# Cross-attention with a low-rank FFN: engine orders rewritten, four weight units in quarters, scores ahead of values

## What was changed

Transfers: x is loaded first, ahead of the context; q 1 and q 2 now come in quarters, as k 0 and q 0 did already, and v 0 comes in halves. The mask follows q 2's quarters.

TensorE's list: k 1 is projected in one piece, and the scores of pairs 1, 2 and 3 stand ahead of the values products of pairs 0, 1 and 2. The transposition of pair 3's probabilities stands ahead of output 4 and its values product between the halves of output 4.

VectorE's list: normalisation stands right behind the masking for pairs 1 and 2, and the additions for q 3 and q 7 go to GpSimd, so that VectorE does only that of q 1. ScalarE's list: the eight exponentials of a pair stand together, and the high parts are made at other places. The semaphore of the exponentials now counts once for each pair.

```diff
--- before.py
+++ after.py
@@ -42,8 +42,9 @@
 PROJECTIONS = [u for u in UNITS if u[0] != "o"]
 CHUNKS = 4
 
-BY_CHUNKS = 2
-SLICED = {"q": 1, "k": 1, "v": 0, "o": 0}
+BY_CHUNKS = 4
+BY_HALVES = 5
+SLICED = {"q": 3, "k": 1, "v": 0, "o": 0}
 
 
 SPLIT_UNITS = [u for u in UNITS if u[0] in "vo"]
@@ -59,7 +60,7 @@
 
 ROPES = [u for u in UNITS if u[0] in "qk"]
 NTH_ROPE = {u: n for n, u in enumerate(ROPES)}
-TURNED_BY_VECTOR = [("q", 1), ("q", 3), ("q", 7)]
+TURNED_BY_VECTOR = [("q", 1)]
 TURNED_BY_POOL = [u for u in ROPES if u not in TURNED_BY_VECTOR]
 
 
@@ -135,6 +136,7 @@
 
         raw_in = [sem(f"raw_in{i}") for i in range(RAW)]
         chunk_in = [[sem(f"chunk_in{n}_{c}") for c in range(CHUNKS)] for n in range(BY_CHUNKS)]
+        half_in = [sem(f"half_in{i}") for i in range(2)]
         x_in, c_in, mask_in, rope_in = (sem(n) for n in ("x_in", "c_in", "mask_in", "rope_in"))
         u1_in, v1_in, u2_in, v2_in, b1_in, b2_in = (sem(n + "_in") for n in ("u1", "v1", "u2", "v2", "b1", "b2"))
         out_st = sem("out_st")
@@ -170,7 +172,9 @@
 
             if AT[u] < BY_CHUNKS:
                 return chunk_in[AT[u]][c], 16
-            return raw_in[slot(u)], 16 * (AT[u] // RAW + (slot(u) >= BY_CHUNKS))
+            if AT[u] < BY_HALVES:
+                return half_in[c // 2], 16
+            return raw_in[slot(u)], 16 * (AT[u] // RAW + (slot(u) >= BY_HALVES))
 
         def multiplied(u):
 
@@ -221,15 +225,16 @@
 
         @block.sync
         def _(sp):
+            sp.dma_start(x[:], t["x"]).then_inc(x_in, 16)
             sp.dma_start(cf[:], t["ctxT"]).then_inc(c_in, 16)
             for n in range(BY_CHUNKS):
                 u, g = UNITS[n]
                 for c in range(CHUNKS):
                     sp.dma_start(raw[:, n, c], t["w" + u + "_chunks"][g, c]).then_inc(chunk_in[n][c], 16)
-                    if (n, c) == (0, 0):
-                        sp.dma_start(x[:], t["x"]).then_inc(x_in, 16)
             sp.dma_start(mask_raw[:], t["mask"]).then_inc(mask_in, 16)
-            for n in range(BY_CHUNKS, len(UNITS)):
+            for i in range(2):
+                sp.dma_start(raw[:, BY_CHUNKS, 2 * i:2 * i + 2], t["wv"][0, :, 2 * i:2 * i + 2]).then_inc(half_in[i], 16)
+            for n in range(BY_HALVES, len(UNITS)):
                 u, g = UNITS[n]
                 if n >= RAW:
 
@@ -348,15 +353,17 @@
                 act.wait_ge(*multiplied(("v", i)))
                 copy(v[:, i * E:(i + 1) * E], bank_of(("v", i))).then_inc(v_ok, 1)
 
-            def exp(j, gl):
+            def exp(j):
                 act.wait_ge(sm_max, j + 1)
                 if j:
                     act.wait_ge(tp_full, j)
-                for p in range(2):
-                    for b in range(B):
-                        c = slice(b * S, (b + 1) * S)
-                        ins = nc.scalar.activation(probs[:, p, gl, c], sm[:, p, gl, c], ACT.Exp,
-                                                   bias=rmax[:, p, gl, b:b + 1], accum_out=rsum[:, p, gl, b:b + 1])
+                for gl in range(2):
+                    for p in range(2):
+                        for b in range(B):
+                            c = slice(b * S, (b + 1) * S)
+                            ins = nc.scalar.activation(probs[:, p, gl, c], sm[:, p, gl, c], ACT.Exp,
+                                                       bias=rmax[:, p, gl, b:b + 1],
+                                                       accum_out=rsum[:, p, gl, b:b + 1])
                 ins.then_inc(sm_exp, 1)
 
             def probs_by_keys(j):
@@ -379,35 +386,28 @@
             tables_by_place()
             keys_across(0)
             high(2)
-            exp(0, 0)
             values(0)
-            exp(0, 1)
+            exp(0)
             probs_by_keys(0)
-            keys_across(1)
+            exp(1)
             heads_high(0)
             high(2)
-            exp(1, 0)
-            exp(1, 1)
-            high(2)
+            keys_across(1)
             probs_by_keys(1)
+            high(4)
             values(1)
-            high(2)
+            exp(2)
             heads_high(1)
             high(2)
-            exp(2, 0)
-            exp(2, 1)
+            probs_by_keys(2)
+            high(4)
+            heads_high(2)
+            exp(3)
             high(2)
-            probs_by_keys(2)
-            high(1)
-            heads_high(2)
-            high(1)
-            exp(3, 0)
-            exp(3, 1)
-            high(1)
             probs_by_keys(3)
-            high(1)
+            high(2)
             heads_high(3)
-            high(4)
+            high(2)
             act.wait_ge(ucol_full, 1)
             nc.scalar.activation(ucol[:], UB[:, 0:RANK], ACT.Copy, scale=1.0 / E).then_inc(ucol_ok, 1)
 
@@ -493,7 +493,7 @@
                     dve.wait_ge(mask_ok, 1)
                     dve.wait_ge(fill_ok, 1)
                 else:
-                    dve.wait_ge(sm_exp, 2 * j)
+                    dve.wait_ge(sm_exp, j)
                 dve.wait_ge(s_full, j + 1)
                 nc.vector.copy_predicated(sm[:].rearrange("p h g c -> p h (g c)"),
                                           mask8[:].rearrange("p (h g) c -> p h (g c)", h=2),
@@ -503,7 +503,7 @@
                                      negate=True).then_inc(sm_max, 1)
 
             def normalise(j):
-                dve.wait_ge(sm_exp, 2 * j + 2)
+                dve.wait_ge(sm_exp, j + 1)
                 nc.vector.reciprocal(rinv[:], rsum[:]).then_inc(sm_inv, 1)
                 dve.wait_ge(sm_inv, j + 1)
                 cols = probs[:].rearrange("p h g (b k) -> p (h g b) k", k=S)
@@ -525,37 +525,34 @@
             rope_products(("q", 0))
             rope_products(("q", 1))
             rotate(("q", 1))
+            rope_products(("q", 2))
             low(2)
             masked(0)
-            rope_products(("q", 2))
+            rope_products(("q", 3))
             normalise(0)
-            rope_products(("q", 3))
-            rotate(("q", 3))
             rope_products(("k", 1))
+            masked(1)
+            normalise(1)
+            rope_products(("q", 4))
             heads_low(0)
-            masked(1)
             low(2)
-            rope_products(("q", 4))
-            normalise(1)
             rope_products(("q", 5))
             low(4)
+            masked(2)
+            normalise(2)
+            rope_products(("q", 6))
             heads_low(1)
-            masked(2)
             low(2)
-            rope_products(("q", 6))
-            normalise(2)
             rope_products(("q", 7))
-            rotate(("q", 7))
             low(2)
+            masked(3)
             heads_low(2)
-            low(1)
-            masked(3)
-            low(1)
             low(1)
             normalise(3)
             low(1)
+            low(4)
             heads_low(3)
-            low(4)
+            low(2)
 
 
             dve.wait_ge(*multiplied(("o", NG - 2)))
@@ -730,30 +727,29 @@
             scores(0)
             values(0)
             project(("q", 3))
-            project(("k", 1), (0, 1))
+            project(("k", 1))
             transpose_probs(0)
-            project(("k", 1), (2, 3))
+            scores(1)
             attend(0)
-            scores(1)
             project(("q", 4))
             project(("q", 5))
             transpose_probs(1)
             output(0)
             values(1)
+            scores(2)
             attend(1)
-            scores(2)
             project(("q", 6))
             project(("q", 7))
             transpose_probs(2)
             output(1)
+            scores(3)
             attend(2)
-            scores(3)
             output(2)
             output(3)
+            transpose_probs(3)
             output(4, (0, 1))
-            transpose_probs(3)
+            attend(3)
             output(4, (2, 3))
-            attend(3)
             output(5)
             pe.wait_ge(usum_ok, 1)
             nc.tensor.matmul(UB[:, 0:RANK], ones[:], usum[:], start=True, stop=True).then_inc(ucol_full, 1)
```

## The computation

```python
x = x + xattn(_layernorm(x), ctx, ctx, pos, mask, Wq, Wk, Wv, Wo)
x = x + ffn(_layernorm(x), U1, V1, U2, V2, b1, b2)

# xattn: E = 512, H, KVH, D = 32, 8, 128
q = (query @ Wq).reshape(nb, q_len, H, D).transpose(0, 2, 1, 3)
k = (key @ Wk).reshape(nb, q_len, KVH, D).transpose(0, 2, 1, 3)
v = (value @ Wv).reshape(nb, q_len, KVH, D).transpose(0, 2, 1, 3)
q = q * cos + _rotate_half(q) * sin
k = k * cos + _rotate_half(k) * sin
scores = jnp.einsum('bhqd,bhkd->bhqk', q, k) / jnp.sqrt(jnp.float32(D))
scores = jnp.where(mask == 0, jnp.float32(-1000000000.0), scores)
attn = jax.nn.softmax(scores, axis=-1)
x = jnp.einsum('bhqk,bhkd->bhqd', attn, v)
return x.transpose(0, 2, 1, 3).reshape(nb, q_len, H * D) @ Wo
```

## Baseline

| | before |
|---|---|
| median of 3 runs | 117.25 us |
| the profiled execution | 117.03 us |
| its span | 115.2 us (cores 113.1 to 115.2) |
| TensorE busy (matmul) | 100.1 us, 87% |
| VectorE busy | 66.2 us, 57% |
| ScalarE busy | 50.6 us, 44% |
| GpSimd busy | 21.0 us, 18% |
| read from HBM | 24.60 MB, 216 GB/s over the span |
| mean granted TensorE clock, core 7 | 0.969 |

### Its profile

The page is one execution under the profiler, slowest core; times in us unless marked ns, Lnnn a source line. Parts: engine busy times, 40 slices in busy tenths (PEclk is TensorE's granted clock), DMA queues, the critical chain, the costliest instruction groups (busy, mean ns, idle before and its releaser), DMA issues.

```text
span 115.2 us, 1903 instructions; the slowest of 8 cores (113.1 to 115.2 us)
## 1 busy us (share of the span) xinstructions
PE 100.1 (87%) x746; PEld 89.9 (78%) x746; DVE 66.2 (57%) x93; ACT 50.6 (44%) x123; POOL 21.0 (18%) x23
## 2 busy tenths in 40 slices
PE   6988938999999999918999993999967998799980
PEld 6978938999899999917779993888835786679960
DVE  0450080085927316999706999969542799736422
ACT  5202203060470239782019697282755695127520
POOL 4140049000040040044300004260000006060000
PEclk9999998599999999997699999999999999999999
DMA  3998999999999999999999639998400000000002
GB/s 81 238 237 297 338 333 330 341 381 313 327 333 347 341 338 324 355 321 330 370 333 333 245 54 341 278 298 274 143 0 0 0 0 0 0 0 0 6 0 91
DMA packets 5608, 24.98 MB, mean 217 GB/s; under 512 B 864, under 2 KB 1344, under 8 KB 3168
## 3 DMA queue, kind: packets, MB, share of 16 engines
q1 hardware_dynamic: 5552, 24.74, 66.8%
q0 software_dynamic: 48, 0.13, 0.3%
HBM read 24.60 MB, written 0.26 MB: 216 GB/s over the span
## 4 chain that ended last, share of the span: by engine, by line
PE 43%; DVE 27%; DMA 10%; ACT 7%; issue 5%; SPq 5%; POOL 1%; DVEq 0%
PE QB L608 14%; DVE wl L435 13%; DMA raw<-wq_d 10%; DVE probs L435 4%; SPq L228 3%; DVE t L435 3%; DVE ol L435 3%; ACT oh L306 3%; PE YB L632 3%; PE YB L631 2%; PE YB L635 2%; PE OB L792 2%; PE TP L679 2%; ACT probs L358 2%; PE OB L695 2%
## 5 line engine op out<-in xcount | busy, mean ns | idle before, releaser
L608 PE MATMUL QB<-xT,raw 128*128 128x128 f32 x256 | 31.6, 286 | 2.3 <-DMA raw<-wq_d 2.3
L608 PEld LDWEIGHTS QB<-xT,raw 128*128 128x128 f32 x256 | 30.7, 201 | 2.7 <-DMA raw<-wq_d 2.5
L435 DVE TENSOR_TENSOR wl<-raw,wh 128x1024 fp32r<-128x1024 f32 x20 | 26.3, 1354 | 9.8 <-ACT wh L306 9.8
L306 ACT ACTIVATE wh<-raw 128x1024 fp32r<-128x1024 f32 x20 | 20.1, 1049 | 7.8 <-DMA raw<-wv_d 5.6
L358 ACT ACTIVATE probs<-sm,rmax 128x64 f32<-128x64 f32 x32 | 10.7, 335 | 9.0 <-DVE rmax L502 9.0
L280 POOL TENSOR_TENSOR qT<-t 128x512 f32<-128x512 f32 x5 | 7.3, 1453 | 35.9 <-DVE t L435 35.9
L631 PE MATMUL YB<-wh,oh 128*128 128x512 f32 x28 | 12.2, 437 | 0.0
L632 PE MATMUL YB<-wh,ol 128*128 128x512 f32 x28 | 11.8, 421 | 0.0
L435 DVE TENSOR_TENSOR t<-QB,cos 128x512 f32<-128x512 f32 x9 | 6.2, 684 | 9.0 <-PE QB L608 9.0
L635 PE MATMUL YB<-wl,oh 128*128 128x512 f32 x28 | 9.3, 416 | 0.0
L679 PE MATMUL TP<-ident,probs 128*128 128x128 f32 x16 | 2.6, 283 | 6.3 <-DVE probs L435 6.3
(11 more groups left out here) (114 smaller groups left out, 152.6 us busy)
## 6 DMA issues: line engine op xcount, KB each, us to landing
raw<-wo_d SPq DMA_DIRECT2D x8, 1024.0 KB, 13.4
raw<-wq_d SPq DMA_DIRECT2D x7, 1024.0 KB, 19.1
raw<-wv_d SPq DMA_DIRECT2D x2, 1024.0 KB, 18.0
v<-v_d SPq DMA_DIRECT2D x1, 1376.0 KB, 11.7
raw<-wk_chunks_d SPq DMA_DIRECT2D x4, 256.0 KB, 6.6
raw<-wq_chunks_d SPq DMA_DIRECT2D x4, 256.0 KB, 8.0
raw<-wk_d SPq DMA_DIRECT2D x1, 1024.0 KB, 20.6
raw<-u_d SPq DMA_DIRECT2D x1, 640.0 KB, 10.5
```

Source lines behind the costliest of these rows:

```text
L306: return nc.scalar.activation(dst, src, ACT.Copy)
L435: return nc.vector.tensor_tensor(o, a, b, op)
L608: return nc.tensor.matmul(dst[:, n // 2, n % 2], raw[:, slot(u), c, n * P:(n + 1) * P], src[:, c, :], start=start, stop=c == CHUNKS - 1, s ...
```

## On the chip

Faster: a run takes 4.6% less time than it did.

The changed kernel takes 112.64 us, the median of 4 runs (111.41 to 113.49), beside 119.04 us for the kernel before on the same chip (4 runs). The ratio of the undisturbed runs is 0.954, with a 95% interval of 0.943 to 0.965: faster by 4.6%.

A forecast was written before the change was run, and what follows sets the result against it. The prediction took TensorE to bound the kernel, busy 100.1 of 115.2 us. Gains of 6.3 + 2.3 + 1.6 + 1.1 = 11.3 us, less about 3 us, gave net -8.3 us: 109 us, between 105.5 and 113.5 us.

The forecast's parts named there:

- full sum of 11.3 us: All predicted gains on TensorE: 6.3 us and 2.3 us of waits, 1.6 us and 1.1 us of low clock.
- 3 us taken back: Predicted loss of about 3 us: later output weight splits that some products wait for, and q 7's slower addition on GpSimd.
- q 1 and q 2 in quarters: Weight transfers near the start: removes TensorE's 2.3 us wait for q 1's whole block and 1.6 us of low clock.
- The waits for the probabilities: TensorE's three waits for normalised probabilities: most of 6.3 us goes, as normalisation follows masking and scores precede the values product.
- the low clock behind the second product: Stretch of 9.5 us at clock 0.88 after waits for probabilities: about 1.1 us of low clock goes with them.
- pair 1's late normalisation: VectorE began it at 50.49, after the last exponential ended at 49.58, because splits and rotary products stood ahead of it.
- Weight splits that come late and hold up the products: Output weights: VectorE idles behind each masking (2.7 us, four times), so splits come later and some products wait.
- q 7's addition on GpSimd: Right ahead of the last scores: the addition takes 1.3 us on GpSimd instead of 0.7.
- the way to be slower: VectorE's four blocked stretches, 10.8 us, delay splits until every output product waits and the clock falls: about 120 us; slower: 0.04.

## Review

### Why the prediction was right in its direction and wrong in its size

The prediction was 109 us, 8.3 us less than before: a full sum of 11.3 us for waits and low clock that go, less 3 us taken back. Measured were 112.64 us, a ratio of 0.954 to the kernel before, which is about 5.4 us of 117; the profiled span fell by 5.6 us.

The main cause of the gain is what was predicted. TensorE no longer waits for the normalised probabilities, 6.3 us in three waits before and none after. With the new engine lists and the old transfers the kernel took 112.59 us against 116.96 beside it, and these waits were gone; with the new transfers alone it took 114.45 us and they were all there. The gain stayed short because TensorE now stands up to 2.9 us in its last scores until q 7 is added.

- q 1 and q 2 in quarters, forecast to remove 2.3 us of waiting and 1.6 us of low clock: the wait and the low clock went, but only 2.7 of the 3.9 us arrived. In the profiled core TensorE waits for the rotary table (0.9 us), and 2.0 instead of 1.0 us for k 0's quarters. The transfers alone gave 2.5 us.
- The waits for the probabilities (6.3 us) and the low clock behind the second product (1.1 us), forecast to go: right. By the transposition of pair 2 the changed kernel was 7.2 us ahead, and the stretch that had run at a granted clock of 0.88 ran at 1.00. The forecast put pair 1's late normalisation down to the splits and rotary products ahead of it. Its length of 1.75 us instead of 0.69 has another cause: GpSimd added two products at the same time (last section).
- Weight splits that come late and hold up the products, forecast as part of the 3 us taken back: wrong. TensorE waited 0.9 us for splits in all after, and 0.8 us before.
- q 7's addition on GpSimd, forecast as "1.3 us instead of 0.7" inside the 3 us taken back: this is the step that failed, a term mis-sized. It cost 4.4 to 4.6 us: TensorE stood 2.9 us in the last scores, and the 4 us behind it ran at a granted clock of 0.57, another 1.7 us.

Why that term was so large: the forecast priced the addition and not the chain that leads to it. The addition itself took 2.17 us, not 1.3, because VectorE split weights at the same time, and it began 5 us after q 7 was projected. In VectorE's list q 7's products stand behind pair 2's normalisation, which waits for eight exponentials, behind q 6's products, one split of heads and two of weights. The chain from the masking of pair 2 to the end of the addition takes 13.4 us (58.48 to 71.93). TensorE needs 12.7 us from the end of pair 2's scores to the point where it wants q 7 (56.40 to 69.11). With the handovers between engines that makes 0.8 us of waiting even if the masking starts at once, and with the new lists and the old transfers, where it started 0.28 us behind the scores, the wait was 1.1 us on every core. The other 1.8 us come with the new transfers: ScalarE waited 3.3 to 4.6 us for output unit 1 on the eight cores, where it had waited at most 1.4 us with the old transfers, and the masking of pair 2 stood behind that unit's split. It began 2.08 us behind its scores on the slowest core, and on all eight TensorE's wait is this delay plus 0.8 us.

What shows it: with q 7's products made right behind q 6's, and nothing else changed, the kernel took 107.64 us, ratio 0.922, and the wait and the low clock were gone, on a core whose masking was as late (58.55 us). With VectorE doing the addition, the wait shrank by about 1.6 us for the same delay; two of four undisturbed cores still waited, 0.4 and 0.5 us, and the four took 104.3 to 105.5 us. So with this term taken out the gain was 9.3 us (116.96 less 107.64) of the full sum of 11.3 us. Of the 2 us that are missing, about 1.2 us are what the quarters brought too little, and 0.7 us is a new wait for pair 3's probabilities.

The forecast saw VectorE blocked behind each of four maskings, 2.7 us each, 10.8 us in all, and named this as the way to be slower. It happened behind the maskings of pairs 1 and 2 alone, 2.83 us each, 5.7 us together: in the new list other steps stand between masking and normalisation of pairs 0 and 3. It mattered only through q 7.

Why output unit 1 lands later with the new transfers isn't settled. It isn't issued later: in the changed kernel its transfer was issued at 33.28 us and ScalarE could take it up at 55.12; with the old transfers, on a core that issued it at 33.61, at 52.32. The median time from issue to landing of the output units was 13.4 us before, 11.0 us with the lists alone, 17.0 us with the transfers alone and 18.9 us after, so it goes with the transfers. That more units share the engines because their buffers are free sooner is only argued.

### What to carry to other kernels

When an engine's list is rewritten so that a blocking step moves forward, follow what stands behind that step down to the next thing that TensorE needs, and compare the length of that chain with TensorE's work between the same two points; a chain that is too long by itself shows as the same wait on all cores (here 1.1 us), and a late transfer ahead of it as a wait that differs from core to core (1.6 to 2.9 us). A step that several engines wait for (here q 7's products, 1.3 us) belongs ahead of splits that nobody needs yet. A wait in a kernel bound by TensorE can cost more than its length: on the slowest core 2.9 us of waiting brought 1.7 us of low clock with it. It need not: in the same execution the clock fell behind this wait on five of eight cores, and on the other three, which had waited 1.7 to 2.3 us, it stayed at 1.00. Since the slowest of the eight cores counts, the fall is still to be reckoned with.

### What the runs showed of the hardware

GpSimd's addition and VectorE's work on two tensors in SBUF held each other up, with a clear pattern. VectorE's two weight splits beside q 7's addition, in the changed kernel (count: shortest, median, longest in ns):

```profile
L435 DVE TENSOR_TENSOR wl<-raw,wh x2: 1206/1742/2277, 69.6 to 70.7; 128x1024 fp32r<-128x1024 f32 x2
```

The first split began at 69.60 and took its usual 1.2 us; the addition was released at 69.76 and took 2.17 us, about the rest of that split (0.9) and its usual 1.28; the second split began at 70.7 and took 2.28 us, about the rest of the addition (1.2) and its own 1.2, less a small overlap. In these times each waits for the rest of the other's instruction. Beside splits of heads, which read one input from PSUM, the additions took 1.28 to 1.30 us. The Trainium skill, "SBUF — State Buffer", section "Who interferes with whom", states that a VectorE instruction with two SBUF inputs contends with a GpSimd instruction that reads SBUF, and calls the ports that the two share an exclusive lock. This case's trace agrees. Moving an addition to GpSimd freed VectorE of 0.69 us here, and its splits beside it took 3.41 instead of 2.35 us.

The same had already happened in the kernel before, to the normalisation of pair 1:

```profile
50.42 1.26 POOL L280 TENSOR_TENSOR qT<-t 128x512 f32<-128x512 f32 x1 [8.38 <-DVE t L435]
50.49 1.75 DVE L435 TENSOR_TENSOR probs<-probs,rinv 128x512 f32<-128x512 f32 x1
```

It began 0.07 us behind GpSimd's addition and took 1.75 us, about the rest of the addition (1.19) and its own 0.69, less a small overlap; it took 1.75 or 1.76 us on all eight cores. Pair 2's took 1.75 us as well, begun at 70.08, behind an addition begun at 70.02. In the changed kernel no addition ran beside either and each took 0.69 us, so by this sum about 1.1 of the 2.8 us for which TensorE had waited for pair 1's probabilities came from the addition.
